# The assumed pace that places gathered chunks among the dense ones, 1.335 per gather in place of 1.31

**Profile.** How to read it: one execution, slowest core, us unless ns; L and a number is a source line. 1 busy time by engine, 2 the same in 40 slices (tenths; PEclk the granted TensorE clock), 3 DMA queues, 4 the chain that set the end, 5 groups by cost and what they waited for, 6 DMA issues and landing times.

```text
span 2387.7 us, 32996 instructions
## 1 busy us (share of the span) xinstructions
PE 2171.7 (91%) x13508; PEld 1366.0 (57%) x13508; DVE 830.2 (35%) x1532; ACT 493.2 (21%) x611; POOL 1325.0 (55%) x1285
## 2 busy tenths in 40 slices
PE   5566799999999999999999999999989999899993
PEld 2455565566656666566665666666655565555552
DVE  4998933333112331123311233233353011112132
ACT  3777411122111221112211122122231000100000
POOL 2000377760777707777077770777700777637773
PEclk8557799999999999999999999999999999999996
DMA  4225565544555455554555545555554665656762
GB/s 122 98 121 214 180 235 165 188 111 164 178 187 189 119 167 176 188 183 126 167 177 189 189 120 167 185 185 181 181 153 137 199 215 182 211 194 220 249 203 66
DMA packets 180956, 410.88 MB, mean 172 GB/s; under 512 B 30319, under 2 KB 114541, under 8 KB 180030
## 3 DMA queue, kind: packets, MB, share of 16 engines
q1 hardware_dynamic: 76294, 276.35, 34.0%
q0 software_dynamic: 41040, 84.20, 12.6%
q10 hardware_dynamic: 63464, 48.15, 6.6%
HBM read 341.15 MB, written 67.44 MB: 171 GB/s over the span
## 4 chain that ended last, share of the span: by engine, by line
PE 75%; DVE 9%; POOL 7%; DMA 4%; issue 3%; ACT 1%; POOLq 0%; ACTq 0%; DVEq 0%
PE banks L1275 53%; POOL scratch L442 7%; PE banks L1358 4%; PE banks L1359 3%; PE banks L1360 3%; DMA scratch<-m_rows,idxT 3%; PE banks L1349 3%; DVE scratch L805 2%; DVE scratch L808 2%; PE banks L1350 2%; PE banks L1389 2%; PE banks L1432 1%; PE banks L1267 1%; DVE scratch L803 1%; PE banks L1242 1%
## 5 line engine op out<-in xcount | busy, mean ns | idle before, releaser
L442 POOL DMA_INDIRECT scratch<-m_rows,idxT x1260 | 1306.5, 1037 | 935.9 <-issue 350.0
L1275 PE MATMUL banks<-ring,parts 128*128 128x448 fp8e3 (+1 forms) x4312 | 851.6, 356 | 5.4 <-ACT arena L645 3.0
L1275 PE MATMUL banks<-ring,arena 128*128 128x448 fp8e3 (+1 forms) x3234 | 640.9, 356 | 9.9 <-DVE arena L1029 9.0
L1275 PEld LDWEIGHTS banks<-ring,parts 128*128 128x128 f16 x4312 | 416.4, 98 | 397.0 <-issue 20.3
L1275 PEld LDWEIGHTS banks<-ring,arena 128*128 128x128 f16 x3234 | 313.1, 98 | 306.5 <-issue 15.6
L1349 PE MATMUL banks<-scratch 128*128 128x128 fp8e3 x1260 | 168.7, 221 | 56.4 <-DMA scratch<-m_rows,idxT 54.8
L1242 PE MATMUL banks<-scratch 128*128 128x125 f16 x1010 | 112.7, 288 | 85.5 <-DVE scratch L808 80.9
L1033 DVE SCALAR_TENSOR_TENSOR arena<-banks,c_hh,arena 128x448 f32<-128x448 f32 x70 | 47.9, 684 | 365.0 <-ACT arena L547 364.8
L1349 PEld LDWEIGHTS banks<-scratch 128*128 128x128 f16 x1260 | 123.2, 98 | 82.2 <-DMA scratch<-m_rows,idxT 61.7
L1350 PE MATMUL banks<-scratch 128*128 128x128 fp8e3 x1260 | 168.9, 221 | 0.0
L547 ACT ACTIVATE arena<-banks,c_gate 128x448 f32<-128x448 f32 x70 | 44.4, 635 | 548.6 <-PE banks L1360 548.6
(11 more groups left out here) (220 smaller groups left out, 1812.4 us busy)
## 6 DMA issues: line engine op xcount, KB each, us to landing
ring<-pair_counts SPq DMA_DIRECT2D x136, 896.0 KB, 4.6
ring<-pair_counts SPq DMA_DIRECT2D x102, 672.0 KB, 4.1
scratch<-m_rows,idxT POOLq DMA_INDIRECT x1260
scratch<-edge_hot SPq DMA_DIRECT2D x60, 288.0 KB
pair_counts<-ring SPq DMA_DIRECT2D x3, 5600.0 KB, 16.6
ring<-pair_counts SPq DMA_DIRECT2D x28, 512.0 KB, 4.1
m_rows<-parts ACTq DMA_DIRECT2D x28, 448.0 KB, 3.3
pair_counts<-arena SPq DMA_DIRECT2D x2, 5600.0 KB, 16.8
```

The source lines that it names most:

```text
L442: pool.indirect_dma_start(edge_rows[:, n % SLOTS, :], None, rows_d[layer % 2], bass.IndirectOffsetOnAxis(ap=idxT[:, i:i + 1], axis=0), bou ...
L1275: return pe.matmul(psA[:, b, 0:width], m_rows[layer % 2][:, t, part, :], pair[:, b * H:b * H + width, r], start=t == part == 0, stop=t == ...
```

**Timings so far.**

- time, median of 3 (lowest to highest): 2385.56 us (2384.36 to 2387.56)
- the profiled execution: its own time / span: 2389.68 us / 2387.7 us
- TensorE busy, matmul: 2171.7 us (91%)
- TensorE busy, weight load: 1366.0 us (57%)
- GpSimd busy: 1325.0 us (55%)
- VectorE / ScalarE busy: 830.2 us (35%) / 493.2 us (21%)
- gathers L442: 1260, mean 1037 ns
- TensorE idle ahead of L1349 for gathered rows: 54.8 us in 28 waits
- granted clock of TensorE, mean: 0.94

**Task.**

```python
def step(h, w):                                   # five times
    m = h @ w
    agg = segment_sum(m[src], dst)                # 6250 x 128
    gi, gh = agg @ gru_wih.T + gru_bih, h @ gru_whh.T + gru_bhh
    ...
    return (1.0 - z) * n + z * h
out = sigmoid(relu(relu(h) @ dec_w1.T + dec_b1) @ dec_w2.T + dec_b2)
x = layernorm(x + out)

def layer(h, W, b):                               # twice, 128 -> 256 -> 128
    return relu((h + segment_sum(h[src], dst) / denom) @ W + b)
x = layernorm(x + layer(layer(x, W1, b1), W2, b2))
```

**Change tried.** One constant of the plan: the assumed time from one gather to the next, `GATHER_US`, is 1.335 in place of 1.31. The kernel computes the same sums with the same instructions; only the places of gathered chunks among the dense ones differ.

```diff
 STAGE_US = {"gates0": 3.7, "gates1": 3.7, "rows": 1.8, "dec1": 1.6, "dec2": 1.8, "x1T": 1.8, "hid": 3.2, "y": 3.6, "mean": 1.8}
-DENSE_US, GATHER_US, LANDING_US, EDGE_US = 0.765, 1.31, 10.0, 0.115
+DENSE_US, GATHER_US, LANDING_US, EDGE_US = 0.765, 1.335, 10.0, 0.115
 GATHERS = [gather_plan(layer) for layer in range(7)]
```

**Predicted.** TensorE was taken as the bound, 91% busy with dense products, its stalls for gathered rows lying directly on the path. Two thirds of 29.8 us going gave 2385.6 - 20 = 2365.6 us; predicted 2366 us, between 2355 and 2382.

**Effect.** New time over old: 0.9895, so faster.

| | before | after |
|---|---|---|
| time, median of 4 (lowest to highest) | 2386.56 us (2384.36 to 2387.77) | 2361.55 us (2357.47 to 2364.24) |
| ratio, 95% interval | | 0.9895 (0.9878 to 0.9912) |
| profiled execution: own time / span | 2389.68 / 2387.7 us | 2364.24 / 2362.3 us |
| TensorE idle ahead of L1349 for gathered rows | 54.8 us, 28 waits | 38.3 us, 17 waits |

A forecast was written before the change was run, and what follows sets the result against it.

The forecast's parts named there:

- stalls of the first five layers: TensorE waits for gathered rows, 9.3 + 5.2 + 5.5 + 4.8 + 5.0 = 29.8 us, two to four stalls each; 20 us expected to go.
- the place in the middle of unit 4: Layers 1 to 3: where ten gathers stood in one place, the demand becomes four gathers lower.
- TensorE's busy share of 91%: Where the change acts, the dense products were said to keep TensorE busy 91% of the span.
- Two thirds of the waits go: First five layers: two thirds of the 29.8 us of waits for gathered rows expected to go, 20 us.
- two or four gathers later: Layers 1 to 3: two to four gathers later give 2.7 to 5.3 us relief against longest waits of 3.0 to 4.5 us.
- 1.335 about fits the real 1.33: GpSimd's stream: 179 gathers took 236.8 us, 1.33 us each, so 1.31 was optimistic and 1.335 about fits.
- Chunks were said to stand behind their dense chunk: Order of work: a dense chunk is followed by as many gathered chunks as the plan thinks have landed.
- The last two layers gain and lose nothing: Last layer waits 16.6 us but its gather stream runs unbroken, so it gains and loses nothing; layer 5 likewise.
- The feared other side: Layers 5 and 6: slots free late, GpSimd stops, six gathers cost 8 us, early stalls shift; 2393 us; slower chance 0.09.

**Why the prediction was right, and where it missed.**

**The main cause.** TensorE works in a fixed order, and in that order it came too early for two gathers in each of layers 1 to 3, the 53rd and the 139th. It stood still for 5.2, 5.5 and 4.8 us there. With the new constant two and four fewer gathers are asked for ahead of the same dense chunks, so the rows have that much more time; the waits fell to zero in all three layers, and the layers became 7.1, 6.2 and 6.7 us shorter, 20.0 of the 25.4 us by which the profiled spans differ. That pair of traces flatters them: two more executions of the old kernel had shorter waits, and against those the three layers gained 18 and 14 us. With four gathers moved in each of these three layers and nothing else changed, the kernel took 2372.2 us against 2385.1, ratio 0.9945 (0.9926 to 0.9964), and the three layers were as short as with the full change, to 0.04 us. So by the times these gathers are about 13 of the 25 us. Outside them the traces place 4 to 9 us in layer 0, which took 378.6 to 380.6 us in five traces of the old plan and 374.2 and 371.4 us in two of the new one, and some 2 to 3 us in layer 4 and the last two layers together. These sizes differ from execution to execution and add up to the 25 us only roughly.

GpSimd's gathers also ran a little faster after the change (below), but that did not end the waits: up to the 54th gather of a layer they ran no faster, 70 us from the first in every trace, and up to the 140th 2 us faster, where the standstill was 3.0 to 3.3 us and TensorE now comes for these rows 11.0 us after their issue in place of 4.5 to 4.8.

**The direction and the cause were right, and the size came out near with some luck.** The prediction said 2366 us, 20 us less, from stalls of the first five layers that shrink because fewer gathers are asked for ahead of the same work; measured were 2361.55 us, 25 us less (21 to 29 by the interval). Fewer of the waits went than it said, and a cost that it did not have in its sum went with them, so that two errors met. It pointed at the place in the middle of unit 4, the fifth of a layer's six, where ten gathers stood together; TensorE had not waited there, but at the 139th gather, two places earlier. And it read TensorE's busy share of 91% as that of the dense products: it is that of all matmuls over the whole span, of which the dense ones are 1492.5 us (63%), while in layers 1 to 3 all matmuls together came to 98%.

**The term that was mis-sized: a standstill was priced at its idle time alone.** The prediction added up the waits of the first five layers, 29.8 us, and took two thirds, 20 us. The waits that went were 16.8 us (29.8 to 13.0), less than that, and the gain in these layers was 26.3 us: the 16.8 us, 10.4 us by which the same matmuls were busy for less time, and 0.9 us lost to new waits for other engines. What was missing from the sum is the clock: behind standstills of about 3 us the granted clock was near half (0.55 over the 5 us from 785 us on), the 1.2 GHz level, and 18 gate matmuls took 6.2, 5.0 and 6.35 us in place of 3.7, 6.4 us in all. The Trainium skill (TensorE: Matmul & The Clock Gate, "Part 1: The HAM clock gate") has just these two states, 1.2 GHz for an idle array and 2.4 GHz for a busy one; the trace agrees, with gate matmuls 0.37 us apart at the one and 0.20 us at the other. That the standstill causes the low clock is borne out by the traces: in three executions of the old kernel eight standstills of 2.97 to 3.47 us had slow gates behind them and one of 1.56 us had not, and with 3.0 us of work put in its place the gates took 3.7 us in all three layers. That the 6.4 us count in the time of the kernel is not shown: the kernel with that work put in took 2384.95 us, ratio 1.000 (0.9987 to 1.0013), while in its trace layers 1 to 3 were 6 to 12 us shorter (2 to 3 us of that by shorter waits elsewhere) and the stretch ahead of the first layer was 4 to 5 us longer.

**"Two thirds of the waits go", in every layer alike, was wrong in its spread.** In layers 1 to 3 all went, as two or four gathers later, 2.7 and 5.3 us by the prediction's own figures, are more than the waits of 1.8 to 2.2 and 3.0 to 3.3 us there; the fraction of two thirds followed from nothing. In layer 0 and layer 4 little went (9.3 to 8.6 us, 6.2 in another execution of the same plan; 5.0 to 4.4 us, 4.3 in the other). In layer 0 gathers are issued 1.42 us apart on average, not 1.33, so neither 1.31 nor 1.335 fits; the standstills only moved from the 63rd, 139th and 141st gather to the 99th and 159th. With a constant of 1.36 in the first five layers and the old plan in the last two these waits went too (0.4 us left); in that trace layer 0 was 9 us and layer 4 5 us shorter than with 1.335, and layers 1 to 3 were 3 us longer. That execution took 2352.96 us, yet the median of five, 2363.39 us, is close to that with 1.335; why the others did not gain as much is open.

**"1.335 about fits the real 1.33" was true of the profile before and not after.** In layers 1 to 3 the stream then ran at 1.315 to 1.317 us per gather, 235.4 to 235.7 us from first to last where it had been 237.2 to 238.2 (1.321 to 1.324 us in another execution of the same plan). GpSimd alone needs 1.30 us (1.00 us of issue and 0.30 us to the next); the rest comes from longer issues, which stand beside operations of VectorE (last section).

**Chunks were said to stand behind their dense chunk; they stand ahead of it.** The program does the gathers of a place before its stages and its dense chunk, unless a new tile of 18 begins there. The text ahead of the prediction has the same slip. The estimate rests on how many gathers fewer are asked for up to a given place, which is the same either way, so it cost nothing here.

**"The last two layers gain and lose nothing" held to one or two microseconds.** The last layer waited 16.6 us before and 16.8 after, and its stream of gathers ran unbroken both times; the two layers together took 594.9 and 593.5 us, and 593.7 to 595.5 us in all seven traces of their old plan. With the old plan kept in these two layers the kernel took 2365.52 us, ratio 0.9916 (0.9891 to 0.9941). That interval overlaps the full change's 0.9895 (0.9878 to 0.9912), but its four times all lie above the full change's four: a microsecond or two, perhaps more, may belong there.

**The feared other side did not come.** GpSimd did not run short of slots, also not in the last two layers, where the longest pause between two gathers of a layer was 0.31 us after the change; with gathers up to eight later than before in the first five layers it was 0.32 us, and one of the middle layers took 235 us from its first gather to its last.

**What to carry to other kernels.**

Where an engine works in an order fixed ahead of time beside a stream from another, look up which single items it waits for and how late they are; delaying a few of them past work that is ready removes the wait whole, as long as the stream has buffers. Price a standstill of TensorE of some 3 us with the matmuls behind it, not with its idle time alone: here 1.3 to 2.7 us came on top of it at most such places, and nothing at some. And profile an unchanged kernel more than once before a difference of 10 us in 2400 is read from one pair of traces: here the waits of three layers were 15.5, 14.4 and 12.6 us in three executions.

**What the runs showed of the hardware.**

**GpSimd's issue of a gather grows while VectorE works.** Most issues took 1.00 us. In layer 0 VectorE makes the marks of the gathered edges, one operation of 2.56 us per tile, and ten issues of that layer took 2.1 to 3.4 us. One of them, VectorE first, then GpSimd, after the change:

```profile
411.94 2.56 DVE L920 TENSOR_TENSOR scratch<-dstT,iota_h 128x2304 uint8<-128x2304 f16 x1 [7.17 <-PE banks L1350]
```

```profile
411.21 0.99 POOL L442 DMA_INDIRECT scratch<-m_rows,idxT  x1 [0.30 <-issue]
412.51 2.85 POOL L442 DMA_INDIRECT scratch<-m_rows,idxT  x1 [0.30 <-issue]
415.67 0.99 POOL L442 DMA_INDIRECT scratch<-m_rows,idxT  x1 [0.30 <-issue]
```

In layers 1 to 3 after the change 23 issues took over 1.05 us, from 1.09 to 1.89 us, and each of them overlapped one of VectorE's operations of 0.62 or 1.08 us with two inputs from SBUF; other issues overlapped such an operation and took no longer than usual. The Trainium skill (GPSIMD Engine Reference, "Key points") says that GpSimd shares its SBUF interfaces with VectorE and contends with its operations of two SBUF inputs; the trace agrees with 2.85 us in place of 1.00 here, though no run took VectorE's operation away to test it.

**The clock does not fall behind every wait of the same length.** A wait of 3.43 us in layer 4 of one execution of the old kernel, and one of 3.30 us in the kernel with four gathers moved, had gates of 3.7 us behind them, while waits of 3.19 and 3.46 us for the same gather in the other two executions of the old kernel had gates of 5.3 us. In layer 0 after the change a wait of 3.56 us was followed by no slow matmul either.

**The stretch ahead of the layers varies.** The first dense matmul stood between 272.7 and 277.8 us in the eight traces, though nothing ahead of it was changed in any of them.
